# Splitting attention row maxima on GpSimd and scaling expert outputs on ScalarE

**Profile.** The page is one execution under the profiler, slowest core; times in us unless marked ns, Lnnn a source line. Parts: engine busy times, 40 slices in busy tenths (PEclk is TensorE's granted clock), DMA queues, the critical chain, the costliest instruction groups (busy, mean ns, idle before and its releaser), DMA issues.

```text
span 907.0 us, 14657 instructions
## 1 busy us (share of the span) xinstructions
PE 718.2 (79%) x5097; PEld 363.7 (40%) x5097; DVE 641.9 (71%) x1395; ACT 459.0 (51%) x922; POOL 197.3 (22%) x195
## 2 busy tenths in 40 slices
PE   3438787787888988877979998888888779899980
PEld 1135222222232323344534544323233436699880
DVE  7536889898898977657678775856552379678824
ACT  4110233353666866624455556677556243477761
POOL 8700000000000000611303132000000027646770
PEclk9655558687898988987999888879889789789996
DMA  6989010101001010011314131200000501134445
GB/s 150 160 204 190 16 42 1 41 1 44 4 1 51 2 50 3 2 37 43 66 47 85 43 77 32 52 1 1 1 2 2 186 7 47 58 54 69 59 43 145
DMA packets 58810, 47.98 MB, mean 53 GB/s; under 512 B 5745, under 2 KB 52465, under 8 KB 58257
## 3 DMA queue, kind: packets, MB, share of 16 engines
q1 hardware_dynamic: 47986, 37.31, 16.8%
q0 software_dynamic: 10752, 9.73, 7.2%
HBM read 27.89 MB, written 18.94 MB: 52 GB/s over the span
## 4 chain that ended last, share of the span: by engine, by line
PE 43%; DVE 27%; DMA 9%; issue 7%; ACT 6%; SPq 5%; POOL 2%; ACTq 0%; POOLq 0%; DVEq 0%
DVE part_max L1038 12%; PE bank L1500 11%; PE bank L1485 8%; SPq L584 4%; PE bank L1466 4%; PE bank L1599 3%; ACT arena L847 3%; DMA k_d<-arena 3%; PE bank L1427 2%; PE bank L1585 2%; DMA acc_d<-arena,add_to 2%; DMA q_stack<-max_part 2%; POOL in_segment L742 2%; PE bank L1470 2%; DVE routeT L1110 1%
## 5 line engine op out<-in xcount | busy, mean ns | idle before, releaser
L847 ACT ACTIVATE arena<-bank 128x512 f32<-128x512 f32 (+3 forms) x640 | 304.4, 537 | 265.0 <-PE bank L1485 138.6
L1038 DVE TENSOR_REDUCE part_max<-bank 128x1 f32<-128x512 f32 (+3 forms) x640 | 356.5, 604 | 90.1 <-PE bank L1466 48.8
L1466 PE MATMUL bank<-k_stack,q_stack 60*128 60x512 bf16 (+3 forms) x640 | 219.0, 404 | 64.2 <-DVE part_max L1038 43.7
L1485 PE MATMUL bank<-q_stack,k_stack 60*128 60x512 bf16 (+3 forms) x640 | 202.8, 393 | 31.6 <-DMA q_stack<-max_part 19.0
L1500 PE MATMUL bank<-arena,v_aug 128*32 128x512 f32 (+3 forms) x1280 | 171.6, 613 | 0.0
L1485 PEld LDWEIGHTS bank<-q_stack,k_stack 60*128 60x128 bf16 x640 | 51.0, 97 | 195.2 <-ACT arena L847 115.3
L1466 PEld LDWEIGHTS bank<-k_stack,q_stack 60*128 60x128 bf16 x640 | 56.0, 98 | 113.1 <-DVE part_max L1038 85.1
L742 POOL DMA_INDIRECT in_segment<-cand_at_d,row_of x16 | 15.3, 954 | 288.1 <-DVE segment_of L1130 283.5
L1470 PE MATMUL bank<-hide_q,ident_b 64*128 64x128 bf16 x512 | 75.9, 243 | 0.0
L779 POOL DMA_INDIRECT acc_d<-arena,add_to x39 | 60.8, 1560 | 35.5 <-ACT arena L927 29.0
L1489 PE MATMUL bank<-hide_k,ident_b 64*128 64x128 bf16 x512 | 64.7, 227 | 0.0
(11 more groups left out here) (262 smaller groups left out, 854.1 us busy)
## 6 DMA issues: line engine op xcount, KB each, us to landing
arena<-in_fc_dram SPq DMA_DIRECT2D x32, 256.0 KB, 2.8
q_stack<-q_d SPq DMA_DIRECT2D x8, 384.0 KB, 7.4
rows_d<-arena SPq DMA_DIRECT2D x3, 890.5 KB, 7.2
lay1b<-rows_d SPq DMA_DIRECT2D x13, 205.5 KB
acc_d<-zeros SPq DMA_DIRECT2D x2, 1088.0 KB, 5.3
q_stack<-in_w_dram SPq DMA_DIRECT2D x1, 2048.0 KB, 9.1
arena<-acc_d SPq DMA_DIRECT2D x8, 256.0 KB, 4.9
q_d<-arena SPq DMA_DIRECT2D x4, 384.0 KB, 8.1
```

Source lines behind the costliest of these rows:

```text
L847: act.activation(probsT[:, n % NP, lo:QC], bank[2 + n % 3][:, lo:QC], ACT.Exp).then_inc(probsT_ready, 1)
L1038: dve.reduce_max(part_max[:, k % 3, j % 2 * (G // 2) + j // 2, a, kc:kc + 1], bank[MAX_BANKS[n % 3]][:, 0:w], AX.X).then_inc(max_read, 1)
L1466: mm = pe.matmul(bank[MAX_BANKS[n % 3]][:, 0:w], q_stack[rows, c, slot, P * a:P * (a + 1)], k_stack[rows, g, QC * kc:QC * kc + w], start=T ...
L1485: mm = pe.matmul(bank[2 + n % 3][:, lo:QC], k_stack[rows, g, P * kt:P * (kt + 1)], q_stack[rows, c, slot, lo:QC], start=True, stop=True)
```

**Starting point.**

| what | value |
|---|---|
| time, median of 3 runs | 911.07 us (910.53 to 912.99) |
| profiled execution | 908.91 us, span 907.0 us |
| busy PE / DVE / ACT / POOL | 718.2 / 641.9 / 459.0 / 197.3 us |
| 110 to 200 us, of 90.0: PE / DVE / ACT | 70.25 / 81.54 / 34.57 us |
| 200 to 280 us, of 80.0: PE / DVE / ACT | 65.17 / 72.42 / 40.77 us |
| 280 to 420 us, of 140.0: PE / DVE / ACT | 116.44 / 104.72 / 84.98 us |
| 420 to 580 us, of 160.0: PE / DVE / ACT | 146.50 / 116.76 / 89.38 us |
| the four operations of a split (L1051 to L1054), median | 268, 279, 215, 280 ns |
| a gate product on VectorE (L1145), median | 342 ns |

**Reference program.**

```python
scores = einsum('bhgqd,bhkd->bhgqk', qg, k) * scale
attn = softmax(scores + bias, axis=-1)            # causal
out = einsum('bhgqk,bhkd->bhgqd', attn, v)
...
logits = xn @ router_weight.T + router_bias
probs = softmax(logits, axis=-1)
_, idx = top_k(logits.T, 128)                     # per expert
h = gelu(einsum('ecd,efd->ecf', xn[idx], fc1_weight) + fc1_bias)
y = einsum('ecf,edf->ecd', h, fc2_weight) + fc2_bias
gates = take_along_axis(probs.T, idx, axis=1)
output = zeros.at[idx].add(y * gates[:, :, None])
gate_sums = zeros.at[idx].add(gates)
g = silu(output / gate_sums)
```

**Modification.** The turned maxima are copied from PSUM by ScalarE into a new tile, `max_whole`; GpSimd splits that copy into the three parts and SyncE waits for GpSimd (`max_part_ready`). The experts' outputs are multiplied by their gates on ScalarE as they leave PSUM, and GpSimd copies the gate column, in the scatter step. Both steps leave VectorE.

```diff
--- before.py
+++ after.py
@@ -276,6 +276,7 @@
         neg_max = sb("neg_max", [P, 2, G * TPC])
         max_part = sb("max_part", [G * TPC, 2, 3, P], BF16)
         max_rest = sb("max_rest", [G * TPC, 2, P])
+        max_whole = sb("max_whole", [G * TPC, 2, P])
         out_rec = sb("out_rec", [P, TPC, G])
         gates1 = sb("gates1", [P, TT, E1])
         combine = sb("combine", [P, TT, E1 + 1])
@@ -426,6 +427,7 @@
         max_ps = sem("max_ps")
         max_read = sem("max_read")
         neg_max_ready = sem("neg_max_ready")
+        max_part_ready = sem("max_part_ready")
         max_rows_in = [sem(f"max_rows_in{i}") for i in range(2)]
         exp_ps = sem("exp_ps")
         probsT_ready = sem("probsT_ready")
@@ -576,7 +578,7 @@
                 if kind == "turn_max":
 
                     g, c = chunks[n]
-                    sp.wait_ge(side_read, side_at[kind, n])
+                    sp.wait_ge(max_part_ready, n + 1)
                     per = G * TPC // 2
                     for half in range(2):
                         for i in range(3):
@@ -746,6 +748,16 @@
                     link(pool.tensor_copy(token_f[:, :], in_segment[:, :]))
                     link(pool.tensor_tensor(token_f[:, :], token_f[:, :], segment_of[:, :], ALU.add))
                     link(pool.tensor_copy(token_of[:, :], token_f[:, :]))
+                elif kind == "turn_max":
+                    whole, out = max_whole[:, n % 2, :], max_part[:, n % 2]
+                    pool.wait_ge(side_read, side_at[kind, n])
+                    if n >= 2:
+                        pool.wait_ge(max_rows_in[n % 2], 96 * (n // 2))
+                    link(pool.tensor_copy(out[:, 0, :], whole))
+                    link(pool.tensor_tensor(max_rest[:, 0, :], whole, out[:, 0, :], ALU.subtract))
+                    link(pool.tensor_copy(out[:, 1, :], max_rest[:, 0, :]))
+                    pool.tensor_tensor(out[:, 2, :], max_rest[:, 0, :], out[:, 1, :], ALU.subtract
+                                       ).then_inc(max_part_ready, 1)
                 elif kind == "gather":
                     if n >= BATCH:
                         pool.wait_ge(side_read, side_at["y", n - BATCH])
@@ -753,9 +765,11 @@
                         taken[:, n % BATCH, :], None, table_d,
                         bass.IndirectOffsetOnAxis(ap=token_of[:, n:n + 1], axis=0)).then_inc(taken_in[n % BATCH], 16)
                 elif kind == "scatter":
-                    pool.wait_ge(side_read, side_at["y", n])
                     if n:
                         pool.wait_ge(scattered, 16 * n)
+                    pool.wait_ge(taken_in[n % BATCH], 16 * (n // BATCH + 1))
+                    link(pool.tensor_copy(weighted[:, n % 2, D:D + 1], taken[:, n % BATCH, D + n:D + n + 1]))
+                    pool.wait_ge(side_read, side_at["y", n])
                     pool.indirect_dma_start(
                         sums_d, bass.IndirectOffsetOnAxis(ap=token_of[:, n:n + 1], axis=0), weighted[:, n % 2, :], None,
                         compute_op=ALU.add).then_inc(scattered, 16)
@@ -857,6 +871,16 @@
                     act.activation(probs[:, :, :], probs[:, :, :], ACT.Exp).then_inc(exp0_ready, 1)
                 elif kind == "routeT":
                     evacuate(kind, n, by_segment, bank[6][0:NCH * E0, :])
+                elif kind == "turn_max":
+                    if n >= 2:
+                        act.wait_ge(max_part_ready, n - 1)
+                    evacuate(kind, n, max_whole[:, n % 2, :], bank[6][0:G * TPC, 0:P])
+                elif kind == "y":
+                    if n >= 2:
+                        act.wait_ge(scattered, 16 * (n - 1))
+                    act.wait_ge(side_ps, side_at[kind, n])
+                    act.activation(weighted[:, n % 2, 0:D], bank[6][:, 0:D], ACT.Copy,
+                                   scale=taken[:, n % BATCH, D + n:D + n + 1]).then_inc(side_read, 1)
                 elif kind == "take":
                     evacuate(kind, n, takenT, bank[6][:, 0:CAP])
                 elif kind == "gelu":
@@ -1043,16 +1067,6 @@
                             neg_max[:, k % 2, :],
                             part_max[:, k % 3, :, :, 0:c + 1].rearrange("p j t c -> p (j t) c"),
                             AX.X, ALU.max, negate=True).then_inc(neg_max_ready, 1)
-                elif kind == "turn_max":
-                    dve.wait_ge(side_ps, side_at[kind, n])
-                    if n >= 2:
-                        dve.wait_ge(max_rows_in[n % 2], 96 * (n // 2))
-                    turned = bank[6][0:G * TPC, 0:P]
-                    link(dve.tensor_copy(max_part[:, n % 2, 0, :], turned))
-                    link(dve.tensor_tensor(max_rest[:, 0, :], turned, max_part[:, n % 2, 0, :], ALU.subtract))
-                    link(dve.tensor_copy(max_part[:, n % 2, 1, :], max_rest[:, 0, :]))
-                    dve.tensor_tensor(max_part[:, n % 2, 2, :], max_rest[:, 0, :], max_part[:, n % 2, 1, :],
-                                      ALU.subtract).then_inc(side_read, 1)
                 elif kind == "turn_out":
                     g, c = chunks[n]
                     turned = bank[6][:, :].rearrange("p (a j r) -> p a j r", a=TPC, j=G)
@@ -1135,14 +1149,6 @@
                     dve.tensor_tensor(hidden0[:, n % BATCH, :].rearrange("p (a t) -> p a t", a=FT),
                                       bank[6][:, :].rearrange("p (a t) -> p a t", a=FT),
                                       hid_bias[:, FT * n:FT * (n + 1)].unsqueeze(2).broadcast_to([P, FT, P]), ALU.add
-                                      ).then_inc(side_read, 1)
-                elif kind == "y":
-                    dve.wait_ge(side_ps, side_at[kind, n])
-                    if n >= 2:
-                        dve.wait_ge(scattered, 16 * (n - 1))
-                    gate = taken[:, n % BATCH, D + n:D + n + 1]
-                    dve.tensor_copy(weighted[:, n % 2, D:D + 1], gate)
-                    dve.tensor_scalar(weighted[:, n % 2, 0:D], bank[6][:, 0:D], gate, None, ALU.mult
                                       ).then_inc(side_read, 1)
                 elif kind == "f0":
 
```

**Outcome.** The edit cost 2.7% of the run time.

The changed kernel took 936.46 us (median of 4 runs, 931.44 to 939.29) against 911.49 us before it: a ratio of 1.0266, 95% interval 1.0219 to 1.0314. It is slower. The profiled execution took 939.29 us with a span of 937.3 us.

What follows compares the result with a forecast made beforehand. VectorE was taken as the fullest engine up to about 280 us, TensorE after 420 us, all in lockstep. Terms: 911 + 5 + 15 + 2 - 6 = 927 us; predicted 926 us, range 917 to 933.

Steps and rivals of the forecast that it cites:

- The stall that was named: Before chunk 7's first scores: its split follows sixteen indirect token loads on GpSimd, so rows come late, a stall of 19 us.
- VectorE's relief: Splits leaving VectorE: only the six in the stretch that VectorE bounds should count, about -6 us.
- the longer route: Chunks elsewhere: a ScalarE copy and a slower split cost tenths of a microsecond to one per chunk, about +2 us.
- The first split: Chunk 0: GpSimd enters its order only once the probabilities' store has landed, delaying the first exponential scores, about +5 us.
- Chunk 7: Split behind token loads: 19 us stall, TensorE's later 8.26 us wait for gathered tokens shrinking by half, net about +15 us.
- The gate products: Late in the kernel: with them VectorE loses about 25 us of work, but has room there, so no gain counted.
- The rival: Gathers wait vanishes whole and VectorE's 25 us all come off the path, about 903 us; chance of faster 0.06.

**Why the prediction was wrong.**

The forecast was 926 us (its terms add up to 927) with a range of 917 to 933. The change was slower, as forecast, and by the mechanism that was named, but the time was 936.46 us, outside the range: the loss was 25.0 us where 15 was forecast. The stall that was named came at nearly the size that was named. What failed are the smaller terms: VectorE's relief was put too high, the longer route too low, and TensorE's clock behind the stall at nothing.

**The main cause.** GpSimd does its steps in one order, and chunk 7's split stands right behind sixteen indirect loads of token numbers. ScalarE had its copy, the split's input, ready at 371.74 us and the split began at 391.17. TensorE waited 18.33 us for the rows, and VectorE and ScalarE stood still with it, since all follow the same order. With the splits of chunks 7 and 8 alone put back on VectorE the changed kernel took 916.68 in place of 936.46 us. With all work left on VectorE, but chunk 7's rows held back until the token loads had landed and the first gather until chunk 8's split, the old kernel took 926.31 us in place of 910.0.

Outside chunks 7 to 10, where the stall falls, six traced kernels can be set side by side: three with the splits on VectorE and three with them on GpSimd (in one of these without the splits of chunks 7 and 8). An entry is the time in us from TensorE's transposition of one chunk's maxima to that of another.

| chunks | kernel before; with the two waits; with only the gate products moved | changed kernel; with two splits put back; with the gate products put back | difference of the means |
|---|---|---|---|
| 0 to 1 | 29.12, 28.51, 29.12 | 32.34, 33.08, 32.60 | +3.8 |
| 1 to 4 | 156.49, 156.97, 154.32 | 153.80, 152.77, 153.25 | -2.7 |
| 4 to 7 | 96.11, 96.56, 96.82 | 99.60, 100.71, 97.73 | +2.9 |
| 10 to 15 | 220.06, 220.46, 220.32 | 223.27, 222.38, 223.24 | +2.7 |
| 15 to the end | 229.78, 231.63, 229.02 | 233.56, 234.01, 234.43 | +3.9 |

Kernels that do the same in a stretch differ there by up to 3.0 us, so each difference is known to 1 or 2 us only.

**The first split, forecast at +5 us: somewhat large.** GpSimd did enter its list only at 90.25 us, after the table store, and the first scores began at 97.18 in place of 93.74 us, +3.4. From chunk 0 to chunk 1 the three kernels lose 3.8 us.

**Chunk 7, forecast at a wait of 19 us, half of a later 8.26 us wait returned, +15 net: the waits were right and a term was missing.** The wait was 18.33 us and the later one fell to 4.37. What was left out, put at nothing, is TensorE's clock. After the wait the next 5.95 us of work ran at a granted clock of 0.50 (1.2 of 2.4 GHz) where it had run at 1.00, and took 8.95 us: +3.0. The Trainium skill, "TensorE: Matmul & The Clock Gate", section "Part 1: The HAM clock gate", says that the engine's default state is the throttled one and that activity releases it; the 0.50 behind the empty stretch agrees. With the order alone changed by two waits, a stretch of 16.46 us nearly without matrix products was followed by 6.74 us for the same work, at 0.70: +0.8. So the price of the clock differs between these two stalls; why stays open. In the changed kernel, from chunk 7's transposition to chunk 9's the trace has 66.06 us against 47.19, +18.9 where +15 was forecast.

**VectorE's relief, forecast at -6 us for six splits, and the longer route, forecast at +2 us in all: the steps that failed.** The relief came in one stretch only. From chunk 1 to chunk 4, where VectorE is the fullest engine, three splits left it, and the three kernels are 2.7 us shorter. The kernel before and the changed one (stretch, its length, busy us and instructions of PE, PEld, DVE, ACT and POOL, the granted TensorE clock as a share of full speed, DMA share, GB/s):

```profile
114.09:270.58 156.49, 125.62 (x797) 39.66 (x796) 141.41 (x289) 70.84 (x143) 0.00 (x0) 0.79 0.08 19
```

```profile
117.29:271.09 153.80, 127.84 (x798) 39.86 (x796) 138.31 (x277) 71.75 (x146) 4.18 (x12) 0.78 0.08 20
```

From chunk 4 on it was lost again, since the path from the turned maxima to the DMA issue had become longer. A split took 1.14 us on VectorE and 1.6 us on GpSimd, with a ScalarE copy of 0.26 us before it. From the transposition of chunk 4's maxima to that of chunk 5's, before and then after:

```profile
270.58:313.15 42.57, 37.31 (x301) 12.77 (x298) 38.64 (x84) 30.29 (x62) 0.00 (x0) 0.92 0.09 28
```

```profile
271.09:314.63 43.54, 38.02 (x300) 12.82 (x298) 37.66 (x80) 30.38 (x63) 1.40 (x4) 0.88 0.09 27
```

VectorE works 0.98 us less and the stretch is 0.97 us longer. TensorE's wait for the chunk's rows had grown from 1.43 to 2.69 us:

```profile
277.95 0.39 PE L1485 MATMUL bank<-q_stack,k_stack 60*128 60x512 bf16 x2 [1.43 <-DMA q_stack<-max_part]
```

```profile
278.64 0.61 PE L1491 MATMUL bank<-q_stack,k_stack 60*128 60x512 bf16 x2 [2.69 <-DMA q_stack<-max_part]
```

For chunks 5 and 6 the same wait grew from 1.49 and 1.49 us to 2.57 and 1.96. The three together are 2.8 us, as much as the kernels lose from chunk 4 to chunk 7. From chunk 10 to chunk 15 they lose another 2.7 us, and the waits for rows there (chunks 10, 13 and 14) grew from 1.41, 1.66 and 1.35 us to 2.13, 2.47 and 2.15, by 2.3 together. So the longer route took some 5.6 us where 2 was forecast, and the relief gave 2.7 where 6 was.

The forecast had the changed kernel 1 us ahead (+5 - 6) when chunk 7's maxima were turned. It was 4.0 us behind, and the two variants that are the same up to there 4.4 us (two splits put back) and 1.0 us (gate products put back): 2 to 5 us worse than forecast. The two variants that are the kernel before up to there stood at +0.2 and -1.8 us.

The Trainium skill, "GPSIMD Engine Reference", section "Engine selection", puts elementwise work on VectorE, with GpSimd about twice as slow for two inputs and near line rate for one. Here the two-input step took 416 against 279 ns, a factor of 1.5, and the casts 280 against 215 to 269: the direction agrees, the factor is smaller.

**The end, which the forecast gave nothing of its own: +3.9 us, cause open.** From chunk 15's transposition to the end the three kernels with the splits on GpSimd lose 3.9 us. Part of it goes with TensorE's clock. From chunk 15's transposition to the last turned outputs, before and then after:

```profile
677.22:700.31 23.09, 19.79 (x153) 7.54 (x153) 5.50 (x19) 14.02 (x32) 1.26 (x2) 0.84 0.01 3
700.31:714.21 13.90, 8.38 (x85) 4.69 (x85) 5.00 (x17) 5.39 (x15) 1.27 (x2) 0.91 0.36 122
```

```profile
703.74:728.69 24.95, 22.76 (x153) 8.31 (x153) 4.45 (x15) 14.40 (x33) 2.65 (x6) 0.71 0.01 1
728.69:745.29 16.60, 11.08 (x86) 5.75 (x86) 4.99 (x17) 5.54 (x15) 1.26 (x2) 0.71 0.29 101
```

The same matrix products are busy for 33.8 in place of 28.2 us at 0.71 in place of 0.84 and 0.91. Between the same two ends all three traced kernels with the last splits on GpSimd take 41.6 us, at 0.71 in both stretches. The three with them on VectorE take 37.0 to 39.9 us, at 0.78 to 0.84 and then 0.83 to 0.91; the kernel before is the shortest of them. Why the clock stays lower was not tried and stays open.

**The gate products, counted as no gain late in the kernel: right.** With them alone moved to ScalarE the kernel took 910.31 against 910.0 us. With them alone put back into the changed kernel it took 932.21 in place of 936.46 us, a difference that is not clear of noise.

**The rival, that the wait for gathered tokens vanishes and all of VectorE's 25 us come off the path, for 903 us: did not happen.** VectorE's busy time fell by 20.1 us, not 25, and its idle time before the max reductions rose from 90.1 to 161.9 us.

**What to carry to other kernels.**

Before a step moves to an idle engine, read what stands ahead of it in that engine's own order: GpSimd was busy for 22% of the span, yet one burst of indirect loads stood in front of one split and cost most of the 25 us (19.8 of them went when that split and the next were put back). A step on the path between two engines should be judged by its length from input to output, not by the busy time that it takes off the fuller engine. Price a long wait of TensorE at more than its length: the 5.95 us of work behind it took 3.0 us more here, and 0.8 us more in the variant with a slightly shorter wait.

**What was not expected of the hardware.**

The price of a stall beyond its length: 18.44 us nearly without matrix products were followed by 8.95 us at a granted clock of 0.50, 3.0 us lost again. The amount is not fixed: 16.46 us of the same in another kernel were followed by 6.74 us at 0.70. And GpSimd's pace in issuing indirect loads: sixteen loads of 128 numbers each, 0.95 us busy and 0.30 us apart, hold its queue from 368.88 to 388.83 us.
